# Fewer merged tiles in a distance stage, norm statistics in blocks of partitions, and a forward stage in another order

## The edit

`MERGES` loses its second entry: of every four filters of a group two have a merged tile in place of three, which takes the merged tiles from 96 to 64 and the steps from 264 to 272. The plan that gives tiles to VectorE and ScalarE is the same function, on the new list.

`Norm` gathers the variances of quarter q in partitions 32q to 32q + 31 instead of in rows 4q to 4q + 3 of the first 32. The square root and the reciprocal run on 128 partitions, and the spreading matmuls of the four quarters read four different groups of 32 rows, strip by strip in place of quarter by quarter.

In the forward stage the spectra are taken and cut around the squares, the transform comes ahead of the recurrence on TensorE, four of the sixteen matrix loads move to ScalarE's queue, the order of the odd ones changes, and the table is stored at the end of this stage, by the same queue as before.

```diff
@@ -71,9 +71,9 @@
 
 
 TAP_ORDER = (4, 3, 5, 7, 1, 6, 8, 0, 2)
-MERGES = {1: (3, 0), 2: (4, 1), 3: (5, 2)}
+MERGES = {1: (3, 0), 3: (5, 2)}
 TURN = GROUPS
-STEPS_PER_TURN = TURN * TAPS - (TURN - 1)
+STEPS_PER_TURN = TURN * TAPS - len(MERGES)
 STEPS = PER_GROUP // TURN * STEPS_PER_TURN
 ACT_TILE, DVE_TILE, DVE_MERGE = 1.45, 0.93, 1.70
 DVE_MATRIX, DVE_EXTRA = 1.1, 0.03
...
@@ -230,18 +230,19 @@
         for q in range(QUARTERS):
             pe.wait_ge(self.squared, q + 1)
             for i in range(STRIPS):
-                row = STRIPS * q + i
-                mm = pe.matmul(self.stat[0][0:RG, 0:STRIP], self.const["gather"][:, RG - 1 - row:2 * RG - 1 - row],
-                               self.sq[:, q, strip(i)], start=(row == 0), stop=(row == QUARTERS * STRIPS - 1))
+                mm = pe.matmul(self.stat[0][RG * q:RG * (q + 1), 0:STRIP], self.const["gather"][:, RG - 1 - i:2 * RG - 1 - i],
+                               self.sq[:, q, strip(i)], start=(i == 0), stop=(i == STRIPS - 1))
         mm.then_inc(self.var_ok, 1)
         hold_clock(pe, self.const, self.stat[QUARTERS - 1], HOLD_NORM)
 
     def pe_spreads(self, pe):
         pe.wait_ge(self.rs_ok, 1)
-        for q in range(QUARTERS):
-            for i in range(STRIPS):
-                mm = pe.matmul(self.stat[q][:, strip(i)], self.const["spread"][:, STRIPS * q + i], self.sd, start=True, stop=True)
-            mm.then_inc(self.spread, 1)
+        for i in range(STRIPS):
+            for q in range(QUARTERS):
+                rows = slice(RG * q, RG * (q + 1))
+                mm = pe.matmul(self.stat[q][:, strip(i)], self.const["spread"][rows, i], self.sd[rows], start=True, stop=True)
+                if i == STRIPS - 1:
+                    mm.then_inc(self.spread, 1)
 
     def act_squares(self, act):
         for q in range(QUARTERS):
...
@@ -250,7 +251,7 @@
 
     def act_roots(self, act):
         act.wait_ge(self.var_ok, 1)
-        act.activation(self.sd, self.stat[0][0:RG, 0:STRIP], ACT.Sqrt, bias=self.const["eps"][0:RG, self.eps:self.eps + 1])\
+        act.activation(self.sd, self.stat[0][:, 0:STRIP], ACT.Sqrt, bias=self.const["eps"][:, self.eps:self.eps + 1])\
            .then_inc(self.sd_ok, 1)
 
     def dve_centre(self, dve):
...
@@ -435,8 +436,10 @@
             norm.dve_centre(dve)
             dve.wait_ge(ident_in, 16)
 
-            dve.tensor_copy(const["spread"], const["ident"][0:RG, 0:QUARTERS * STRIPS, None].to_broadcast([RG, QUARTERS * STRIPS, C]))\
-               .then_inc(spread_ok, 1)
+            for q in range(QUARTERS):
+                rows = slice(RG * q, RG * (q + 1))
+                dve.tensor_copy(const["spread"][rows], const["ident"][rows, RG * q:RG * q + STRIPS, None].to_broadcast([RG, STRIPS, C]))\
+                   .then_inc(spread_ok, 1)
             dve.wait_ge(w_in, 16)
             dve.tensor_scalar(neg[:], w[:], -1.0, None, ALU.mult).then_inc(neg_ok, 1)
             norm.dve_invert(dve)
...
@@ -630,7 +633,13 @@
                 mm.then_inc(set_free, 1)
 
 
-def spectral_forward(nc, dram, const, gates, sp_, mat, mat_in, tab, x, fp, parts_stored):
+def chunk_table(tab, n):
+
+    first = sum(CHUNK_QUADS[:n])
+    return tab[:, first:first + CHUNK_QUADS[n]]
+
+
+def spectral_forward(nc, dram, const, gates, sp_, mat, mat_in, tab, tab_out, x, fp, parts_stored):
 
 
 
...
@@ -649,11 +658,11 @@
         hpart = m.sb("hpart", [128, 3, NF], BF16)
         reach = m.sb("reach", [128, N_OPT])
         turned = m.banks("turned", 2 * B)
-        arp = fp
+        arp = turned
 
 
         norm = Norm(nc, ctx, "bn", const, 1, turned, quarter(x), lambda q: grid(quarter(us, PAD)(q)))
-        fwd = [turned, arp]
+        fwd = [turned, fp]
         dft_in, mu_in, hat_taken, hats_cut, hats_left, hats_stored, hats_in, step, muw_ok = m.sems(
             "dft_in mu_in hat_taken hats_cut hats_left hats_stored hats_in step muw_ok")
         turn_ok, turn_taken, ar_ok, ar_masked, fwd_ok, re_ok, im_ok, padded = m.sems(
...
@@ -669,14 +678,24 @@
             src = fwd[k][2 * p + ri][:, 0:NF].rearrange("c (q f) -> c q f", f=QUAD)
             return src[:, :, :, None].to_broadcast([128, NF // QUAD, QUAD, 2 if p == 0 else 1])
 
+        def load_matrices(eng, odd, s):
+
+            eng.dma_start(mat[s:128:SLOTS, odd].rearrange("k (q e) d -> k q (e d)", q=SLOTS),
+                          dram["mat_parts"][:, :, MAT_PART[s], odd].rearrange("q k c -> k q c")).then_inc(mat_in[odd], 16)
+
         @block.sync
         def _(sp):
             sp.dma_start(mu[:], dram["mu"]).then_inc(mu_in, 16)
             sp.dma_start(dft[:], dram["dft"]).then_inc(dft_in, 16)
-            for odd in range(2):
-                for s in range(SLOTS):
-                    sp.dma_start(mat[s:128:SLOTS, odd].rearrange("k (q e) d -> k q (e d)", q=SLOTS),
-                                 dram["mat_parts"][:, :, MAT_PART[s], odd].rearrange("q k c -> k q c")).then_inc(mat_in[odd], 16)
+            for s in range(SLOTS // 2):
+                load_matrices(sp, 0, s)
+            for s in range(SLOTS // 2):
+                load_matrices(sp, 1, s)
+                load_matrices(sp, 1, s + SLOTS // 2)
+            sp.wait_ge(re_ok, 2 * B)
+            sp.wait_ge(im_ok, 2 * B)
+            for n in range(2, CHUNKS):
+                sp.dma_start(dram["utab"][n, :, 0:CHUNK_QUADS[n]], chunk_table(tab, n)).then_inc(tab_out, 16)
 
         @block.gpsimd
         def _(pool):
...
@@ -696,36 +715,37 @@
                         mm = pe.transpose(turned[2 * k + odd][0:PT, i * C:(i + 1) * C], us[:, k, first:first + 2 * PT - 1:2],
                                           const["ident"][:])
                     mm.then_inc(turn_ok, 1)
-            pe.wait_ge(muw_ok, 1)
-            pe.wait_ge(hat_taken, 1)
-            for q in range(QUARTERS):
-                k, h = divmod(q, 2)
-                for s in range(N_LAG):
-                    mm = pe.matmul(arp[q][:, 0:HALF], muw[:, s, :], us[:, k, PAD - s + h * HALF:PAD - s + (h + 1) * HALF],
-                                   start=(s == 0), stop=(s == N_LAG - 1))
-                mm.then_inc(ar_ok, 1)
             pe.wait_ge(turn_taken, 2 * B)
             pe.wait_ge(dft_in, 16)
             for k in range(B):
                 if k == 1:
-                    pe.wait_ge(ar_masked, QUARTERS)
+                    pe.wait_ge(hat_taken, 1)
                 for p in range(2):
                     for ri in range(2):
                         for i in range(PN):
                             mm = pe.matmul(fwd[k][2 * p + ri][:, 0:NF], ut[:, k, p, i], dft[:, p, i, ri * NF:(ri + 1) * NF],
                                            start=(i == 0), stop=(i == PN - 1))
                         mm.then_inc(fwd_ok, 1)
+            pe.wait_ge(muw_ok, 1)
+            for q in range(QUARTERS):
+                k, h = divmod(q, 2)
+                pe.wait_ge(im_ok if q % 2 else re_ok, q // 2 + 1)
+                for s in range(N_LAG):
+                    mm = pe.matmul(arp[q][:, 0:HALF], muw[:, s, :], us[:, k, PAD - s + h * HALF:PAD - s + (h + 1) * HALF],
+                                   start=(s == 0), stop=(s == N_LAG - 1))
+                mm.then_inc(ar_ok, 1)
 
         @block.scalar
         def _(act):
+            for s in range(SLOTS // 2, SLOTS):
+                load_matrices(act, 0, s)
+            act.wait_ge(hat_taken, 1)
+            act.activation(hpart[:, 0], hat[:], ACT.Copy).then_inc(hats_cut, 1)
             norm.act_squares(act)
+            for part in range(1, 3):
+                act.wait_ge(hats_left, part)
+                act.activation(hpart[:, part], hat[:], ACT.Copy).then_inc(hats_cut, 1)
             norm.act_roots(act)
-            for part in range(3):
-                if part:
-                    act.wait_ge(hats_left, part)
-                else:
-                    act.wait_ge(hat_taken, 1)
-                act.activation(hpart[:, part], hat[:], ACT.Copy).then_inc(hats_cut, 1)
             act.wait_ge(hats_cut, 3)
             act.dma_start(dram["hat_parts"], hpart[:]).then_inc(hats_stored, 16)
             for n in range(2 * B):
...
@@ -754,8 +774,11 @@
                 ins.then_inc(step, 1)
                 dve.wait_ge(step, count[0])
 
+            dve.tensor_scalar(hat[:], fp[0][:, 0:NF], sig[:, 0:1], None, ALU.mult).then_inc(hat_taken, 1)
             norm.dve_centre(dve)
-            dve.tensor_scalar(hat[:], fp[0][:, 0:NF], sig[:, 0:1], None, ALU.mult).then_inc(hat_taken, 1)
+            for part in range(2):
+                dve.wait_ge(hats_cut, part + 1)
+                dve.tensor_tensor(hat[:], hat[:], hpart[:, part], ALU.subtract).then_inc(hats_left, 1)
             norm.dve_invert(dve)
 
             then(dve.memset(sp_["mask"][:], 1.0))
...
@@ -781,22 +804,17 @@
                     then(v)
             v.then_inc(muw_ok, 1)
 
-            for part in range(2):
-                dve.wait_ge(hats_cut, part + 1)
```

(39 more changed lines are left out.)

## The program it belongs to

```python
# x: (16, 128, 28, 28); every core has two images; T = 784 tokens, C = 128
x = x + neg_l1(_ln_c(x), W)      # out[f] = -sum |W[f] - patch|, 3x3 patches, 128 filters
t = tokens(x)
u = _ln_t(t)
t = t + spectral(u) + ar(u)      # 16 filters phi by FFT, matrices Mpp and Mpm (16 x 128 x 128 each);
                                 # ar: 3 lags, 128 x 128 each; a gate mixes four sequence lengths
x = image(t)
x = x + conv3x3(_ln_c(x)) + bias
t = tokens(x)
t = t + experts(_ln_t(t))        # 64 experts, each takes its 8 best tokens
```

## Baseline

| | before |
|---|---|
| three runs, us | 1190.42, 1191.82, 1194.69 |
| median, us | 1191.82 |
| the profiled execution's own time, us | 1180.68 |
| its span on the slowest core, us | 1178.9 (cores 1172.4 to 1178.9) |
| granted TensorE clock, by core | 0.974 to 0.978 |
| busy: PE, DVE, ACT, POOL | 93%, 78%, 75%, 1% |
| distance stage, about | 22 to 768 us of the span |
| forward stage, about | 769 to 817 us |

### Its profile

How to read it: one execution, slowest core, us unless ns; L and a number is a source line. 1 busy time by engine, 2 the same in 40 slices (tenths; PEclk the granted TensorE clock), 3 DMA queues, 4 the chain that set the end, 5 groups by cost and what they waited for, 6 DMA issues and landing times. The chain is left out here.

```text
span 1178.9 us, 28039 instructions; the slowest of 8 cores (1172.4 to 1178.9 us)
## 1 busy us (share of the span) xinstructions
PE 1097.6 (93%) x12641; PEld 624.0 (53%) x12641; DVE 923.6 (78%) x1106; ACT 885.9 (75%) x840; POOL 17.5 (1%) x118
## 2 busy tenths in 40 slices
PE   6999989999999999999999999998799999989996
PEld 5455457566444455445555544565455555546642
DVE  5999999999999999999999999755466666603221
ACT  4999989999999999999999999824355655500220
POOL 1000000000000000000000000000000000200010
PEclk8999989999999999999999999998899999989998
DMA  6001004000002100001200000089211111269976
GB/s 167 2 3 41 2 2 99 2 2 2 1 2 52 49 1 2 2 1 31 71 2 1 2 2 2 28 222 228 94 31 31 34 30 49 51 181 339 336 241 212
DMA packets 27137, 78.01 MB, mean 66 GB/s; under 512 B 4094, under 2 KB 13248, under 8 KB 24920
## 3 DMA queue, kind: packets, MB, share of 16 engines
q1 hardware_dynamic: 25498, 74.30, 22.3%
q10 hardware_dynamic: 1072, 1.10, 0.3%
q0 software_dynamic: 448, 0.80, 0.3%
HBM read 66.75 MB, written 9.44 MB: 65 GB/s over the span
## 5 line engine op out<-in xcount | busy, mean ns | idle before, releaser
L628 PE MATMUL a_acc<-a_diff,a_selectors 128*32 128x378 f32 (+3 forms) x8448 | 689.8, 481 | 42.4 <-ACT a_diff L407 22.0
L407 ACT ACTIVATE a_diff<-a_z,a_neg 128x1512 f32<-128x1512 f32 (+2 forms) x496 | 715.7, 1535 | 14.1 <-PE a_acc L628 8.6
L628 PEld LDWEIGHTS a_acc<-a_diff,a_selectors 128*32 128x32 f32 x8448 | 383.2, 110 | 346.5 <-issue 164.2
L540 DVE TENSOR_SCALAR a_diff<-a_z,a_w 128x1458 f32<-128x1458 f32 (+2 forms) x464 | 429.9, 989 | 7.0 <-PE a_acc L628 6.3
L552 DVE SCALAR_TENSOR_TENSOR a_diff<-a_z,a_w,a_diff 128x1512 f32<-128x1512 f32 x96 | 170.4, 1789 | 0.7
L937 PEld LDWEIGHTS bm_gp<-h_hats,k_mat 128*128 128x128 bf16 x2048 | 95.8, 99 | 87.5 <-ACT h_gf L1030 45.0
L937 PE MATMUL bm_gp<-h_hats,k_mat 128*128 128x96 bf16 (+1 forms) x2048 | 115.0, 210 | 11.7 <-ACT h_gf L1030 6.6
L543 DVE TENSOR_SCALAR a_diff<-a_z,a_w 128x1568 f32<-128x1568 f32 x96 | 97.8, 1033 | 4.8 <-PE a_acc L628 4.3
L998 DVE COPY h_gf<-bm_gp 128x384 f32<-128x384 f32 (+1 forms) x128 | 66.7, 561 | 42.0 <-PE bm_gp L937 34.2
L998 DVE COPY bm_gf<-bm_gp 128x384 f32<-128x384 f32 (+1 forms) x128 | 67.0, 561 | 33.6 <-PE bm_gp L937 33.2
L1030 ACT ACTIVATE bm_gf<-bm_gp 128x384 f32<-128x384 f32 (+1 forms) x128 | 58.2, 496 | 45.8 <-PE bm_gp L937 45.6
(11 more groups left out here) (224 smaller groups left out, 473.3 us busy)
## 6 DMA issues: line engine op xcount, KB each, us to landing
k_w1a<-in_w SPq DMA_DIRECT2D x10, 2048.0 KB, 21.4
a_cand<-in_mat SPq DMA_DIRECT2D x4, 2048.0 KB, 17.2
k_mat<-scratch_mat_parts SPq DMA_DIRECT2D x16, 512.0 KB, 29.1
k_mat<-in_w SPq DMA_DIRECT2D x4, 2048.0 KB, 45.3
scratch_mat_parts<-a_mpart SPq DMA_DIRECT2D x4, 768.0 KB, 7.4
scratch_utab<-h_gf SPq DMA_DIRECT2D x5, 576.0 KB, 12.9
bm_uc<-scratch_utab SPq DMA_DIRECT2D x5, 576.0 KB, 4.9
k_mat<-in_idft SPq DMA_DIRECT2D x2, 1274.0 KB
```

What stands on the lines that cost most here:

```text
L407: act.activation(placed(n, g, t), image(t), ACT.Relu, bias=neg[:, t.j, t.tap, g:g + 1]).then_inc(act_tile, 1)
L540: dve.tensor_scalar(placed(n, g, t), image(t), scalar, None, ALU.max).then_inc(dve_tile, 1)
L628: mm = pe.matmul(to, selectors[:, t.j * PER_GROUP:(t.j + 1) * PER_GROUP], at, start=(n == 0), stop=(n == STEPS - 1), skip_group_check=True)
```

## Measured

New time over old: 0.9699, so faster.

The kernel after takes 1156.45 and 1157.21 us, and the ratio to the kernel before is 0.9699 (95% interval 0.9665 to 0.9733): 36 us faster.

The account below looks back on a forecast made before the run. The prediction took tile making on ScalarE and VectorE to bound the distance stage and transfers the forward stage; 10 us (distance) + 3 (norms) + 2 (forward) = 15, so 1191.8 - 15 = 1177 us, range 1169 to 1188.

Parts of the forecast that it names:

- the makers of tiles set the pace of the distance stage: Distance stage: in 400 to 600 us ScalarE is busy for 200.00 us, VectorE for 196.25, TensorE for 189.81.
- it loses 10 us: Distance stage: fewer merges on VectorE, more tiles spread over VectorE and ScalarE, taking 10 us off the stage.
- taking off 3 us: Distance stage: the saving was put at 10 us, not the 13 us that ScalarE's lost tiles take.
- more tiles would meet a late TensorE: Distance stage: TensorE's slack almost goes, so tiles wait for it; the reason for 10 us, not 13.
- The saving itself: Distance stage: ScalarE loses about 9 tiles, 13 us, and VectorE about as much.
- TensorE's added work: Distance stage: 8 more steps of 2.61 us on TensorE, 21 us.
- The norms, forecast at 3 to 4 us: Four norms: spreads on four groups of rows at once, 3.81 us to perhaps under 2, saving 3 to 4 us.
- the 1 us forecast: Each norm: 1 us saved, as VectorE scales the four quarters behind the spreads rather than between them.
- The forward stage, forecast at 2 us: Forward stage: a second queue may raise the transfer rate somewhat, ScalarE's load issues cost a part; 2 us saved.
- the transfers for the limit of the whole stage: Forward stage: transfer engines busy throughout at 206 GB/s until VectorE goes on at 834.20 us; the bytes stay the same.
- an earlier transform: Forward stage: it brings the next stage little forward, since the recurrence still has to be done.

## Looking back

### Why the forecast of 1177 us missed

The forecast was 1177 us, 15 us faster, in a range of 1169 to 1188, and the kernel took 1157, 36 us less than before. The direction was right, the size less than half of what was measured.

**The main cause of the measured outcome** is the forward stage, and in it the clock: with the edits of this stage alone the kernel took 1173.3 us, 20.4 us less, ratio 0.983. The distance stage gave 10 us in the trace (with its edit alone 10.8), the four norms 8 (alone 7.5 to 9). Of the 20, some 5 are work and waits, and 15 are clock: on the chip of these runs 102 of 104 cores of the kernel before have a mean clock of only 0.95 to 0.96, which a trace puts down to some 160 us, from the recurrence on, at a granted clock of 0.81. With the changed forward stage all 64 cores of eight runs have 0.975 or more. Median spans of cores of the kernel before with and without this stretch are 1189 and 1172 to 1176 us there, and in one execution that has both kinds the stage behind the products starts at 1051.1 us with it and at 1036.3 us without. On another chip, where hardly any core of before has it, the same kernel before takes 1180 us, and the stage's edits without the swap of transform and recurrence give 4.6 us. (The three parts alone add up to about 39 us, 3 more than the change as a whole; this rest is not explained.)

**That the makers of tiles set the pace of the distance stage, and that it loses 10 us** rather than 13, held: 746.0 us became 736.0. But taking off 3 us was in part luck. The reason given was that more tiles would meet a late TensorE. VectorE's tiles did (the idle time in which its largest group waited for TensorE went from 6.3 to 15.5 us), but on ScalarE, which is busy all the time in 400 to 600 us of both traces, this idle time went from 8.6 to 7.1 us. What fell short there is the saving itself: its busy time fell by 8.6 us (715.7 to 707.1), not by 13, as its 488 tiles are a little longer in the mean than the 496 before. TensorE's added work was overrated: 21 us forecast, 11.0 measured.

**The norms, forecast at 3 to 4 us, gave 8.** This is a mis-sized term. Four row groups at once brought the spreads from 3.81 to 1.15 us, and with the scales behind them 1.27 us were saved in the last norm, close to the 1 us forecast. But the sums of the squares, which the forecast left out, went from 2.90 to 2.15 us as well, and all in all a norm is 2.0 us shorter. The Trainium skill, page "TensorE: Matmul & The Clock Gate", section "Measured speedup vs the span model", has 3.07 times for four row tiles; here it was 3.3 times (3.81 over 1.15).

**The forward stage, forecast at 2 us, is the step that failed.** The forecast took the transfers for the limit of the whole stage, so that with the same bytes little could change, and it had no term for the clock. Measured were 20.4 us, 15 of them the clock. The transfers held only the stage's end: in 785 to 790 us of the trace before TensorE was busy for all 5.00 us, and what waited was the first copy over the table's place, 7.45 us for the table's store. That wait vanished: the store was issued 8 us ahead of the products in place of together with them, and the same bytes were through 60 us after the stage's start in place of 65. But the products themselves start 6 us later in the stage, so that the copy comes only 2.8 us sooner, 2.0 of them the norm's. With the wait went a fall of TensorE to its lower level, a granted clock of 0.50 in 832 to 836 us of the trace before, and from there to the last product the new kernel takes 1.6 us less. What was given back is a new wait, 7.32 us of the transform for its constants; an earlier transform was no gain by itself (with the transform put ahead of the recurrence and nothing else, ratio 1.0004 on the other chip).

**What the forecast could not see in the one trace** is the stretch at 0.81. But a sign of it was at hand: the traced execution took 1180.7 us and the timed runs 1190.4 to 1194.7, and the forecast put its savings on top of the median as if the 11 us between were fixed. They were for the most part what the change took away. The traced time is that of the other chip rather than of this one, where all 36 runs of before have the stretch on most cores; it isn't known which chip the trace is from.

**Which edit of the stage keeps the clock up is open.** An idle gap ahead of the recurrence doesn't (the kernel before with such a gap added saw the clock fall to 0.81 behind it, ratio 1.0043), and the gap ahead of the transform isn't needed (the changed stage with matmuls in this gap has a ratio of 0.9846, and a clock of 0.97 or more on every core). In all four traces that have the low clock, it sets in 4 to 12 us after the recurrence's start, where the recurrence came ahead of the transform; with 21 us or more of transform ahead of the recurrence no core had it, in the kernel after and wherever the changed forward stage was run. That points to the order. But the order alone could only be run where the kernel before hardly has the stretch: none of 156 cores against 8 of 194, which is too few. And the order can't be all of it, as with the norms alone, in the old order, 8 of 28 cores were free of the stretch too. So it isn't shown.

### What to carry to other kernels

When the traced execution and the timed runs of one kernel differ by more than their scatter, look for the reason core by core, in the mean granted clock, before adding up savings; a second trace of the unchanged kernel paid more than any other run here. On eight cores a change can be worth more by the clock that is granted behind it than by the work it saves, on one chip and not on another, so compare on the same chip. A wait that a stage leaves at its end (here the store of a table) can be removed by issuing its transfer in the stage before, even when the transfer engines are busy all the time. Here some loads were put on a second queue in the same edit, and no run tells what each of the two did.

### What was unexpected of the hardware

- A granted clock of 0.81, neither 1.2 nor 2.4 GHz, on pairs of cores or on all eight, for 160 to 164 us in each of four traces, starting 4 to 12 us after the first of 24 matmuls of 128 x 128 x 392 and ending in the middle of a steady loop. It cost 15 us of 1190.
- Two chips differ in it: 102 of 104 cores of the same kernel on one, 2 of 98 and 6 of 96 on the other; medians 1193.7 and 1179.9 us.
- Sums into four column groups one after the other, quarter by quarter, took 2.15 us where 32 matmuls into one group took 2.90.
